# A mixture-of-experts and channel-attention kernel: logits with the gate columns held, and another order of the halving work

**Trace summary.** The page is one execution under the profiler, slowest core; times in us unless marked ns, Lnnn a source line. Parts: engine busy times, 40 slices in busy tenths (PEclk is TensorE's granted clock), DMA queues, the critical chain, the costliest instruction groups (busy, mean ns, idle before and its releaser), DMA issues.

```text
span 102.0 us, 1749 instructions
## 1 busy us (share of the span) xinstructions
PE 96.6 (95%) x545; PEld 82.0 (80%) x545; DVE 76.0 (74%) x184; ACT 53.0 (52%) x114; POOL 56.9 (56%) x81
## 2 busy tenths in 40 slices
PE   5996999999999999999999999999999999999890
PEld 3666988778888888888888889899999788899770
DVE  1699477599766967966957662787797999998971
ACT  5149831546474373472562567635432955878430
POOL 6414795970283844834835739999722225468110
PEclk9999999999999999999999999999999999999999
DMA  2899300072996006305990000000000000000033
GB/s 62 241 306 400 126 0 0 3 217 106 265 383 275 0 3 161 157 0 188 421 403 16 0 0 0 0 0 6 0 0 0 3 0 6 0 0 0 0 103 103
DMA packets 3336, 10.09 MB, mean 99 GB/s; under 512 B 632, under 2 KB 1656, under 8 KB 3200
## 3 DMA queue, kind: packets, MB, share of 16 engines
q1 hardware_dynamic: 3040, 9.73, 27.5%
q10 hardware_dynamic: 288, 0.26, 0.8%
HBM read 9.45 MB, written 0.54 MB: 98 GB/s over the span
## 4 chain that ended last, share of the span: by engine, by line
PE 84%; DMA 4%; DVE 2%; SPq 2%; POOL 2%; issue 1%; ACT 1%; DVEq 0%; POOLq 0%
PE bank L666 41%; PE bank L746 22%; PE bank L834 6%; DMA w_raw<-w_moe 4%; PE bank L852 3%; PE bank L692 3%; PE bank L845 2%; PE bank L876 2%; PE bank L722 2%; SPq L246 2%; PE bank L898 1%; POOL v_lo L289 1%; PE bank L815 1%; ACT w_hi L437 1%; DVE expo L1213 0%
## 5 line engine op out<-in xcount | busy, mean ns | idle before, releaser
L289 POOL TENSOR_TENSOR w_lo<-w_raw,w_hi 128x256 fp32r<-128x256 f32 (+1 forms) x31 | 33.4, 1090 | 22.3 <-ACT w_hi L437 18.6
L437 ACT ACTIVATE h_hi<-h 128x512 fp32r<-128x512 f32 (+1 forms) x18 | 10.5, 585 | 27.6 <-DVE h L1052 27.6
L666 PE MATMUL bank<-xn_hi,w_hi 128*128 128x512 f32 (+1 forms) x68 | 19.7, 370 | 0.0
L666 PE MATMUL bank<-xn_lo,w_hi 128*128 128x512 f32 (+1 forms) x68 | 19.6, 370 | 0.0
L666 PE MATMUL bank<-xn_hi,w_lo 128*128 128x512 f32 (+1 forms) x68 | 19.5, 368 | 0.0
L1052 DVE TENSOR_TENSOR h<-ungated,gates 128x512 f32<-128x512 f32 (+1 forms) x18 | 18.9, 1057 | 0.4
L941 DVE TENSOR_TENSOR h_lo<-h,h_hi 128x512 fp32r<-128x512 f32 (+1 forms) x16 | 11.1, 698 | 9.3 <-ACT h_hi L437 9.2
L437 ACT ACTIVATE w_hi<-w_raw 128x512 fp32r<-128x512 f32 (+1 forms) x32 | 15.7, 512 | 0.3 <-PE bank L746 0.2
L1043 DVE TENSOR_TENSOR ungated<-gelu,bank 128x512 f32<-128x512 f32 (+1 forms) x18 | 11.3, 625 | 5.4 <-ACT gelu L481 4.1
L666 PEld LDWEIGHTS bank<-xn_hi,w_lo 128*128 128x128 f32 x68 | 12.2, 188 | 2.4
L666 PEld LDWEIGHTS bank<-xn_lo,w_hi 128*128 128x128 f32 x68 | 12.1, 188 | 2.3
(11 more groups left out here) (154 smaller groups left out, 148.4 us busy)
## 6 DMA issues: line engine op xcount, KB each, us to landing
w_raw<-w_moe SPq DMA_DIRECT2D x7, 768.0 KB, 5.8
gates<-gate_rows SPq DMA_DIRECT2D x3, 512.0 KB, 5.1
wl_raw<-w_attn SPq DMA_DIRECT2D x1, 1024.0 KB, 8.0
x_sb<-x SPq DMA_DIRECT2D x4, 128.0 KB, 2.5
w_raw<-w_moe SPq DMA_DIRECT2D x1, 512.0 KB, 4.8
w_raw<-w_moe SPq DMA_DIRECT2D x1, 256.0 KB, 4.4
out<-expo SPq DMA_DIRECT2D x2, 128.0 KB, 1.7
out<-expo ACTq DMA_DIRECT2D x2, 128.0 KB, 1.7
```

The lines of the kernel that those rows point to most:

```text
L289: nc.gpsimd.tensor_tensor(out_, whole, hi.bitcast(F32), ALU.subtract).then_inc(s, 1)
L437: copy = lambda out_, in_, **k: nc.scalar.activation(out_, in_, ACT.Copy, **k)
L666: last = mm(ps[:, cols], w, xx, start=(k == 0 and t == 0), stop=(k == 2 and t == CT - 1))
```

**Starting point.**

- median of 3 runs: 103.71 us (103.55 to 103.78)
- profiled execution, its own time: 103.75 us
- profiled execution, span of the records: 102.0 us, granted clock 0.998
- TensorE matmuls, busy: 96.6 us (95%)
- VectorE busy: 76.0 us (74%)
- ScalarE busy: 53.0 us (52%)
- GpSimd busy: 56.9 us (56%)
- TensorE's waits for other engines: 1.2 us (L637), 1.1 us (L692), 0.3 us (L876)
- DMA of the attention weights, issue to landing: 8.0 us, 1024 KB

**Computes.**

```python
x = x + moe(_gn(x))       # 8 experts, the best 2 of a token are weighed in
x = x + attention(_gn(x)) # scores between channels, the best 9 of a row and the diagonal kept

# moe, x as (512 tokens, 256 channels)
logits = x @ gate_w.T
probs = softmax(logits)
rw, sel = top_k(probs, 2)
rw = rw / sum(rw)
combine = sum(one_hot(sel, 8) * rw[..., None], axis=1)
for e in range(8):
    h = gelu(x @ w1[e].T) * (x @ w3[e].T)
    out = out + combine[:, e:e + 1] * (h @ w2[e].T)
```

**Patch.** The logits are computed with the gate columns as weights and all 512 tokens moving, four matmuls into 16 rows; ScalarE copies the rows to SBUF, and four transposes, put between the second and third pass of the next `ab_part`, turn them. In the expert loop ScalarE makes `h`'s high half ahead of the next expert's `ab` weights; expert 3's are partly made earlier. The attention weights are loaded right behind the first three experts' and halved in 8 pieces of 256 columns, one per half expert from 2 to 5, high on ScalarE and low on VectorE (before: 4 pieces of 512, low on GpSimd, near the last expert). ScalarE's loop is written out.

```diff
-PIECE = 512
+PIECE = 256
...
+        logit_rows = v[0:2 * E, 0, :]
...
             sp.dma_start(w_raw[:, 2, :], w_moe[2 * P:3 * P, :]).then_inc(w_in[2], 16)
+            sp.dma_start(wl_raw[:], w_attn).then_inc(wl_in, 16)
             sp.dma_start(bias_sb[:], bias).then_inc(bias_in, 16)
...
             sp.dma_start(w_raw[:, 2, :], w_moe[LAST * P:E * P, :]).then_inc(w_in[2], 16)
-            sp.dma_start(wl_raw[:], w_attn).then_inc(wl_in, 16)
...
-            pool.wait_ge(wl_in, 16)
-            for f in range(FT):
-
-                for k in (2 * f, 2 * f + 1):
-                    pool.wait_ge(wl_hi_ready, k + 1)
-                    piece = slice(k * PIECE, (k + 1) * PIECE)
-                    low(wl_lo[:, piece], wl_raw[:, piece], wl_hi[:, piece], wl_lo_ready)
+            for f in range(FT):
                 y_lo(LAST, 1, f, raw=2)
...
             gelu_a(0, 0, reused=False)
+            act.wait_ge(logit_rows_ps, 1)
+            copy(logit_rows, turn_bank[0:2 * E, :]).then_inc(logit_rows_ready, 1)
             ab_hi(1, 1, 1, reused=False)
...
                 y_hi(2, 0, f, raw=2)
+                if f == 0:
+                    act.wait_ge(w_in[1], loads_of(3, 1))
+                    ab_hi(3, 1, 0)
...
-            with act.Fori(1, E // 2 - 1) as i:
-                for s in range(2):
-                    e = 2 * i + s
-                    for f in range(FT):
-                        gelu_a(e, f)
+            act.wait_ge(wl_in, 16)
+            for e in range(2, LAST - 1):
+                s = e % 2
+                for f in range(FT):
+                    gelu_a(e, f)
+                    wl_high((FT * (e - 2) + f) * PIECE)
+                    h_high(e, s, f)
+                    if e == 2:
+                        if f == 0:
+                            ab_hi(3, 1, 1)
+                    else:
                         if f == 0:
                             act.wait_ge(w_in[1 - s], loads_of(e + 1, 1 - s))
                         ab_hi(e + 1, 1 - s, f)
-                        h_high(e, s, f)
-                        y_hi(e + 1, 1 - s, f)
+                    y_hi(e + 1, 1 - s, f)
+            gelu_a(LAST - 1, 0)
+            h_high(LAST - 1, 0, 0)
             act.wait_ge(w_in[2], 32)
             for f in range(FT):
                 ab_hi(LAST, 1, f, raw=2)
-            act.wait_ge(wl_in, 16)
-            for f in range(FT):
-                wl_high(2 * f)
-                wl_high(2 * f + 1)
-                gelu_a(LAST - 1, f)
-                h_high(LAST - 1, 0, f)
-                y_hi(LAST, 1, f, raw=2)
+            y_hi(LAST, 1, 0, raw=2)
+            gelu_a(LAST - 1, 1)
+            h_high(LAST - 1, 0, 1)
+            y_hi(LAST, 1, 1, raw=2)
...
-                for tt in range(TT):
-                    for k, xx in enumerate((xn_hi, xn_lo)):
-                        for t in range(CT):
-                            last = mm(logit_bank[:, tt * 2 * E:(tt + 1) * 2 * E], tokens(xx)[:, t, tt * P:(tt + 1) * P],
-                                      gate_parts[:, t, :, :].rearrange("p k e -> p (k e)"),
-                                      start=(k == 0 and t == 0), stop=(k == 1 and t == CT - 1))
+                for k, xx in enumerate((xn_hi, xn_lo)):
+                    for t in range(CT):
+                        last = mm(turn_bank[0:2 * E, :], gate_parts[:, t, :, :].rearrange("p k e -> p (k e)"),
+                                  tokens(xx)[:, t, :], start=(k == 0 and t == 0), stop=(k == 1 and t == CT - 1))
+                last.then_inc(logit_rows_ps, 1)
+
+            def turn_logits():
+
+                pe.wait_ge(ident_made, 1)
+                pe.wait_ge(logit_rows_ready, 1)
+                for tt in range(TT):
+                    last = nc.tensor.transpose(logit_bank[:, tt * 2 * E:(tt + 1) * 2 * E],
+                                               logit_rows[:, tt * P:(tt + 1) * P], ident[0:2 * E, 0:2 * E])
                 last.then_inc(logits_ps, 1)
...
-            ab(0, 0, 1, reused=False)
+            ab_part(0, 0, 1, 0, before_last=turn_logits)
+            ab_part(0, 0, 1, 1)
...
+            def wl_low(k):
+                dve.wait_ge(wl_in, 16)
+                dve.wait_ge(wl_hi_ready, k + 1)
+                piece = slice(k * PIECE, (k + 1) * PIECE)
+                low(wl_lo[:, piece], wl_raw[:, piece], wl_hi[:, piece], wl_lo_ready)
+
             def unit(e, s, f):
                 multiply(e, s, f)
                 apply_gate(e, s, f)
+                if e < LAST - 1:
+                    wl_low(FT * (e - 2) + f)
                 h_low(e, s, f)
```

More of the change, by code:

```diff
@@ L190, in build_program @@
         gate_hi_ready, gate_lo_ready = sem("gate_hi_ready"), sem("gate_lo_ready")
+        logit_rows_ps, logit_rows_ready = sem("logit_rows_ps"), sem("logit_rows_ready")
         logits_ps, route_step, gap_ready = sem("logits_ps"), sem("route_step"), sem("gap_ready")
@@ L531, in _, with wl_high @@
                 y_hi(2, 0, f, raw=2)
-            def wl_high(k):
-                piece = slice(k * PIECE, (k + 1) * PIECE)
-                copy(wl_hi[:, piece], wl_raw[:, piece]).then_inc(wl_hi_ready, 1)
-            with act.Fori(1, E // 2 - 1) as i:
-                for s in range(2):
-                    e = 2 * i + s
-                    for f in range(FT):
-                        gelu_a(e, f)
+                if f == 0:
+                    act.wait_ge(w_in[1], loads_of(3, 1))
+                    ab_hi(3, 1, 0)
+            def wl_high(first):
+                piece = slice(first, first + PIECE)
+                copy(wl_hi[:, piece], wl_raw[:, piece]).then_inc(wl_hi_ready, 1)
+            act.wait_ge(wl_in, 16)
[9 more added lines that the diff above has]
+                    else:
                         if f == 0:
```

**Predicted.** TensorE's matmuls alone were taken to bound the kernel from 11.66 to 79.4 us; the logits save 1.68 - 0.94 - 0.44 = 0.30 us there, giving 103.4 us, 0.3% faster, range 103.0 to 103.9.

**After the run.** Change in run time: -0.27%.

| | before | after |
|---|---|---|
| median of 22 runs | 103.60 us (103.48 to 104.27) | 103.28 us (103.11 to 104.08) |
| ratio | | 0.9973, 95% interval 0.9962 to 0.9985 |
| span of the profiled execution | 102.0 us | 102.0 us |
| its first matmul of expert 0 starts at | 8.58 us | 8.88 us |
| its last addition starts at | 98.98 us | 98.92 us |

The kernel is 0.27% faster. The two spans are alike because expert 0 starts when `x` and the first weights have landed and `x` is normalized, and that start moves between 8.31 and 9.14 us over the ten profiled executions of this study.

The account below looks back on a forecast made before the run.

Parts of the forecast that it names:

- 0.30 us for the logits: TensorE's path: 1.68 us of narrow matmuls removed, 0.94 of wide matmuls and 0.44 of transposes added, 0.30 us saved.
- work off TensorE buys nothing: From 11.66 to 79.4 us only TensorE's matmuls bound the kernel, so work leaving any other engine gains nothing.
- the chain runs over TensorE alone: From 11.66 to 79.4 us the chain of waits holds only TensorE's matmuls, a 512-column one every 0.233 to 0.237 us.
- the gap before the combine transposes: After the logits: routing starts about 0.5 us later, and this gap was expected to swallow that.
- The prediction's estimate for the loop: Expert loop: a ScalarE cycle of 3.6 to 4.1 us fits against TensorE's 4.19 per half expert.
- the slower outcome of 104.8 us: Expert loop: ScalarE's cycle at 4.4 us, TensorE waiting 0.2 us in some seven units, 1.4 us more; slower had chance 0.13.
- taken at 0.44 us: Four added transposes of the logits on TensorE: assumed to cost 0.44 us, like the four of the combine weights.

**Why the prediction was right in its time, and what it missed.**

**The main cause.** In the changed kernel TensorE sets the end, and the new logits take 0.3 us off its path: four 512-column matmuls (0.92 us) and four transposes (0.35 us) in place of 16 narrow matmuls (1.68 us), less 0.11 us that the 22 matmuls around the transposes lose in sum (5.33 us where they took 5.22). Doing the four wide matmuls twice put 0.92 us onto the distance from expert 0's first matmul to the end, so this time counts one to one. The measured gain is 0.32 us (103.60 to 103.28; the interval allows 0.16 to 0.39), the traces have 0.36. The forecast was 0.30 us for the logits and 103.4 us.

On the price of a narrow matmul, the Trainium skill ("TensorE: Matmul & The Clock Gate", section "LDWEIGHTS (loading the stationary operand)") says that loading weights takes time by their columns, columns / 1.2 in ns, which gives an estimate of 107 ns for 128. The spacing in the trace agrees: the narrow matmuls, each with 128 columns of its own to load and 16 to stream, stood 1.68 / 16 = 0.105 us apart.

**The step that failed: that work off TensorE buys nothing, so that only the logits count.** With the logits alone changed, the kernel took 104.25 us, 0.7% slower than before; the rest alone brought nothing (103.67 us, ratio 1.0008, interval 0.9990 to 1.0026). The gain needs both: the logits' saving, and the halving of the attention weights out of the stretch of the last two experts. So the forecast reached its time partly by luck: it took from the change only the logits, which by themselves lose, and left at nothing the moved halving that turns this loss into the gain. The moved halving also took 0.11 us of TensorE's own time out of the last expert (12.04 us from its first matmul to the attention before, 11.93 after), and a new wait of 0.08 us at expert 4 put 0.06 us back.

Before, that last stretch fitted with nothing to spare. In the kernel before, VectorE's product that frees a bank for expert 7's second image (the last expert takes one image after the other) ended at 70.92 + 0.40 = 71.32 us, and TensorE's weight load (PEld) for that bank followed at 71.40, 0.08 us later. With the logits alone changed, where TensorE stands waiting there, the load followed the product by 0.07 us (72.23 against 72.16), so before there was no time left between them either. The rows of the kernel before:

```profile
70.92 0.40 DVE L1043 TENSOR_TENSOR ungated<-gelu,bank 128x256 f32<-128x256 f32 x1
...
71.40 0.30 PEld L666 LDWEIGHTS bank<-xn_hi,w_hi 128*128 128x128 f32 x2
71.47 0.42 PE L666 MATMUL bank<-xn_hi,w_hi 128*128 128x256 f32 x2
```

That the chain runs over TensorE alone held for the trace that was read, and not for one in which TensorE comes 0.3 us earlier and the other engines later.

**Where the other engines fell behind.** The prediction let the gap before the combine transposes swallow the half microsecond by which the routing starts later. Nearly all of it was swallowed: counted from expert 0's first matmul, GpSimd resumes its low halves behind the routing 0.10 us later (17.55 - 8.88 = 8.67 us against 17.15 - 8.58 = 8.57). Yet expert 2's first gelu came 0.63 us later, and with the logits alone 0.65. What lies between is one change of turn. In the kernel before, VectorE's gating multiply began 0.03 us ahead of GpSimd's next low half:

```profile
26.92 0.42 ACT L437 ACTIVATE w_hi<-w_raw 128x256 fp32r<-128x256 f32 x1 [0.17 <-PE bank L746]
27.39 0.69 DVE L1052 TENSOR_TENSOR h<-ungated,gates 128x512 f32<-128x512 f32 x1
27.42 1.27 POOL L289 TENSOR_TENSOR w_lo<-w_raw,w_hi 128x256 fp32r<-128x256 f32 x1 [5.08 <-ACT w_hi L437]
```

In the changed kernel GpSimd begins first, and the multiply takes 1.23 us in place of 0.69:

```profile
27.52 0.94 POOL L291 TENSOR_TENSOR w_lo<-w_raw,w_hi 128x256 fp32r<-128x256 f32 x1 [4.79 <-ACT w_hi L433]
27.78 1.23 DVE L1065 TENSOR_TENSOR h<-ungated,gates 128x512 f32<-128x512 f32 x1
```

The 0.54 us of that multiply and the 0.09 us by which the multiplies before it ended later make up the 0.63. ScalarE's high half, which GpSimd needs, had waited 0.17 us for TensorE to free the weights' place; with TensorE 0.3 us ahead that wait is gone, so GpSimd's low half begins 0.20 us earlier, counted from the first matmul, while VectorE's multiply comes 0.09 us later. VectorE goes first in both traces with the old logits and GpSimd in all eight with the new ones; no run changes this turn alone, so that the lag comes from it is read from the traces.

With the logits alone the lag lasted to the late stretch: expert 6's second gelu started 67.36 - 8.79 = 58.57 us after the first matmul, before 66.50 - 8.58 = 57.92, again 0.65 later, and the end came 91.04 - 90.40 = 0.64 us later. That this lag is what the kernel lost is this comparison, and no run takes the lag alone away. Without the late halving the lag does no harm: the changed kernel has it too.

**Who holds whom in the last stretch.** On the kernel with the logits alone changed, leaving out GpSimd's late low halves cut the distance from 91.04 to 90.49 us; with expert 6's gelus ahead of ScalarE's copies as well, it fell to 89.96, without a wait. The gelu first with GpSimd's low halves kept left it at 90.97, since VectorE's gating multiply then stood behind GpSimd until 65.04 us. So the late halving cost on two engines, and in that order: GpSimd's low halves held VectorE, and only behind that ScalarE's copies held the gelu. The change takes both away by halving in small pieces in the loop, GpSimd not at all: VectorE takes 0.41 us for 256 columns, GpSimd took 1.74 for 512, beside VectorE.

The multiplies show the mechanism wherever they meet GpSimd: one of two operands from SBUF ends about 0.55 us after GpSimd's low half, however early it began, while the product that reads one operand from PSUM takes 0.69 us with GpSimd busy or not. The Trainium skill ("SBUF — State Buffer", section "SBUF: two separate sides") says that VectorE, with two inputs in SBUF, and GpSimd use a pair of ports that one of them holds for a whole instruction while the other waits. The traces agree: with the gelu first, a multiply ended at 63.29 + 1.75 = 65.04 us, against GpSimd's end at 64.49.

**ScalarE's order.** The prediction's estimate for the loop held: a cycle of 3.80 us (estimated 3.6 to 4.1) under TensorE's 4.19, so that the slower outcome of 104.8 us did not come. The order brings no gain, though: with the old order and all else new the kernel took 103.18 us, and TensorE's one new wait, 0.08 us for a low half of expert 4, was gone. The times don't tell that kernel from the changed one; the traces do (89.94 and 90.04 us).

**The price of the transposes.** The four were taken at 0.44 us, as those of the combine weights. Between their own starts they cost 0.35, and with the 0.11 that the matmuls around them lost 0.46, so the forecast of 0.30 us for the logits came out.

**What to carry to other kernels.**

A bottleneck engine that shows no waits says what its own work costs, and not how much room the others have: before pricing a saving on it, look for the place where another engine's result lands just ahead of its use, and ask what happens when the bottleneck comes earlier. It then also frees its buffers earlier, and an engine that was waiting for them can start ahead of a third and hold it. Work that looks free on an idle engine is not free where that engine shares something with one whose results are awaited; move it to a stretch with slack before, or together with, the saving. And where two executions start at different times, compare from a common instruction on, not by span.

**What was not expected of the hardware.**

GpSimd and VectorE stand in line for each other in both directions, and the wait stands in the instruction's own duration. The same low half of 256 columns took GpSimd 1.27 us when VectorE's multiply began 0.03 us ahead of it, and 0.94 when GpSimd began first; the multiply then took 1.23 us in place of 0.69. So a shift of 0.3 us in who begins moved the one by 0.3 us and the other by 0.5. In the last stretch GpSimd's low half of 512 columns took 1.74 us beside VectorE, and about 1.3 us as a single one in the loop. Four transposes of 16 rows by 128 columns took 0.35 us between wide matmuls, 0.09 us each, but the 22 matmuls around them took 0.11 us more.
